# Three pieces a table in place of four in an embedding kernel that counts its lookups

### What does this kernel compute?

```python
pooled = jax.vmap(lambda tab, ix: jnp.take(tab, ix, axis=0).sum(axis=1))(tables, indices)
x = _mlp(dense_x, bot, sigmoid_last=False)
Tcat = jnp.concatenate([x[:, None, :], jnp.transpose(pooled, (1, 0, 2))], axis=1)
Z = jnp.einsum('bim,bjm->bij', Tcat, Tcat)
li, lj = jnp.tril_indices(ni, k=-1)
R = jnp.concatenate([x, Z[:, li, lj]], axis=1)
return _mlp(R, top, sigmoid_last=True)
```

### Which lines change?

Each of the 22 counted tables is cut into three pieces of 35, 35 and 28 rows in place of four of 28, 28, 28 and 14. The piece made on ScalarE is still number 2, which is now the last one and still has 28 rows. The slots of the high and low parts, of the absolute sums and of the five steps of the bound are set anew: for most tables the matmul of the bound, the maximum behind it and the exponent stand one slot later than before, as does the scale; for the second table the row maximum keeps its slot and the matmul goes from slot 3 to 4; the third table has slots of its own. The first table's last load no longer waits for an earlier one. In the tail, 8 in place of 14 of the 16 early matmuls of the top MLP's first layer stand ahead of the last products and 8 behind them; the layer's last step takes all columns at once in place of two halves of the columns.

```diff
--- before.py
+++ after.py
@@ -38,7 +38,7 @@
 LANES = 2
 UG = 5
 FIELDS = 3
-PIECES = (28, 28, 28, 14)
+PIECES = (35, 35, 28)
 HI_ON_ACT = (2,)
 
 SUMS = 4
@@ -328,33 +328,35 @@
         summed_slot = [-(-FIRST_ROW[q + 1] // ROWS_PER_UNIT) - 1 for q in range(NP)]
 
 
-        hi_slot = {3: 0, 6: 1, 8: 2, UNITS: 3}
-        lo_slot = {4: 0, 7: 1, UNITS: 2, UNITS + 1: 3}
-        second_hi_slot = {4: 0, 6: 1, 8: 2}
-        second_lo_slot = {5: 0, 7: 1}
+        hi_slot = {4: 0, 7: 1, UNITS: 2}
+        lo_slot = {5: 0, 8: 1, UNITS + 1: 2}
         assert all(slot > summed_slot[q] for slot, q in hi_slot.items()) and len(hi_slot) == len(lo_slot) == NP
         HI_BEFORE, LO_BEFORE = sum(s < UNITS for s in hi_slot), sum(s < UNITS for s in lo_slot)
 
         ONEHOT_LEAD = 3
         FIRST_PAIRS = (ONEHOT_LEAD + 1) // 2
 
-        abs_slot = {0: 0, 2: 1, 4: 2, 6: 3}
+        abs_slot = {2: 0, 4: 1, 6: 2}
         MAX_PIECE, MAX_TABLES = 1, 2
-        head_abs_after = {3: 2, 4: 3}
+        head_abs_after = {4: 2}
         HEAD_SPREAD_AFTER = 5
-        first_abs_slot = {0: (1, 2), 1: (1, 3), 3: (2, 0), 6: (2, 1), 7: (2, 2), 8: (2, 3)}
+        first_abs_slot = {0: (1, 2), 3: (2, 0), 5: (2, 1), 7: (2, 2)}
         DENSE_PERIOD, DENSE_SLOT = 2, 5
 
-        ROWMAX_SLOT, SPREAD_SLOT, TOP_SLOT, EXP_SLOT, SCALE_SLOT = 8, UNITS, UNITS + 1, UNITS + 1, UNITS + 2
-
-        early_slot = {ROWMAX_SLOT: 2, SPREAD_SLOT: 3, TOP_SLOT: 4, EXP_SLOT: 4, SCALE_SLOT: 4}
+        ROWMAX, SPREAD, TOP, EXP, SCALE = BOUND_STEPS = range(5)
+        second_table, third_table = (2, 4, 4, 4, 4), (9, 10, 11, 11, 11)
+        later_table = (8, 10, 11, 11, 12)
+
+        def bound_slot(step, table):
+
+            own = (second_table, third_table)[table - 1] if table < 3 else later_table
+            return UNITS * max(0, table - 2) + own[step]
+
+        bound_at = {(step, bound_slot(step, table)): table for step in BOUND_STEPS for table in range(1, C)}
+        assert len(bound_at) == len(BOUND_STEPS) * (C - 1)
 
         def bound_table(step, t, u):
-
-            if t == 0 and u == early_slot[step]:
-                return 1
-            table = t + 2 if u == step else t + 1 if t > 0 and u + UNITS == step else C
-            return table if table < C else None
+            return bound_at.get((step, UNITS * t + u))
 
 
         LO_TAKE_SLOT, POOL_SLOT = 1, 4
@@ -456,10 +458,8 @@
                 sp.wait_ge(chunk_loaded[0][0], 16)
                 sp.dma_start(idx[:, EARLY_TABLES * PG:], count_idx).then_inc(idx_in, 16)
                 load_chunk(0, 2)
-                sp.wait_ge(chunk_loaded[0][1], 16)
-                load_chunk(0, 3)
                 for q in range(NP):
-                    sp.wait_ge(chunk_loaded[q // 2][2 + q if q < 2 else q - 2], 16)
+                    sp.wait_ge(chunk_loaded[q // 2][(q + 1) % NP], 16)
                     load_chunk(1, q)
                 sp.dma_start(look[:, :, :], look_idx).then_inc(look_in, 16)
                 sp.dma_start(top_cols[:, :], top_small).then_inc(top_in, 16)
@@ -494,7 +494,7 @@
                         load_feats(written_after[t - 1])
                     for q in range(NP):
                         load_chunk(t, q)
-                        if q == 2 and t in written_after:
+                        if q == 1 and t in written_after:
                             keep_products(written_after[t])
                 if C - 1 in written_after:
                     load_feats(written_after[C - 1])
@@ -660,17 +660,11 @@
                     nc.tensor.matmul(banks[m][:, 0:B], wt0[own, k, m * P:(m + 1) * P], feats[own, k, :],
                                      start=(k == 0), stop=False)
 
-                def first_top_end(m, half):
-
-                    def own(columns):
-                        return columns.rearrange("p (z a y) -> p a z y", a=2, y=OCTETS // 2)[:, half]
-
+                def first_top_end(m):
                     for k in (CHUNKS - 2, CHUNKS - 1):
-                        last = nc.tensor.matmul(own(banks[m][:, 0:B]), wt0[:, k, m * P:(m + 1) * P],
-                                                own(feats[:, k, :]), start=False,
-                                                stop=(half == 1 and k == CHUNKS - 1))
-                    if half == 1:
-                        last.then_inc(top_mm, 1)
+                        last = nc.tensor.matmul(banks[m][:, 0:B], wt0[:, k, m * P:(m + 1) * P], feats[:, k, :],
+                                                start=False, stop=(k == CHUNKS - 1))
+                    last.then_inc(top_mm, 1)
 
                 def bottom(i):
                     m, terms = bot_steps[i]
@@ -697,7 +691,7 @@
                     for u in range(UNITS):
                         if t + 1 < C:
                             count_unit(t + 1, u)
-                        table = bound_table(SPREAD_SLOT, t, u)
+                        table = bound_table(SPREAD, t, u)
                         if table:
                             spread_max(table)
                         if u == BAG_TURN_SLOT and t in bag_in:
@@ -712,21 +706,18 @@
                 pe.wait_ge(feats_loaded, 16 * (FCH - 2))
                 early_top = [(m, k) for m in range(M1) for k in range(CHUNKS - 2)]
 
-                n0, n1 = len(early_top) * 13 // 20, len(early_top) * 18 // 20
-                for m, k in early_top[:n0]:
-                    first_top(m, k)
-                for m, k in early_top[n0:n1]:
+                before_slots = len(early_top) // 2
+                for m, k in early_top[:before_slots]:
                     first_top(m, k)
                 pe.wait_ge(slots_set, FCH)
                 last_grams(0)
                 last_grams(1)
-                for m, k in early_top[n1:]:
+                for m, k in early_top[before_slots:]:
                     first_top(m, k)
-                for half in range(2):
-                    pe.wait_ge(feats_act, half + 1)
-                    pe.wait_ge(feats_dve, half + 1)
-                    for m in range(M1):
-                        first_top_end(m, half)
+                pe.wait_ge(feats_act, 2)
+                pe.wait_ge(feats_dve, 2)
+                for m in range(M1):
+                    first_top_end(m)
                 for k in range(M1):
                     pe.wait_ge(top_act, k + 1)
                     for m in range(M2):
@@ -849,8 +840,8 @@
                             unpack_unit(t + 1, u)
                         if hi_slot.get(u + UNITS) in HI_ON_ACT:
                             make_hi(t, hi_slot[u + UNITS])
-                        if t + 1 < C and (hi_slot if t > 0 else second_hi_slot).get(u) in HI_ON_ACT:
-                            make_hi(t + 1, (hi_slot if t > 0 else second_hi_slot)[u])
+                        if t + 1 < C and hi_slot.get(u) in HI_ON_ACT:
+                            make_hi(t + 1, hi_slot[u])
                         if t == 0 and u in first_abs_slot:
                             sum_abs(*first_abs_slot[u])
                         if t > 0 and t + 2 < C and u in abs_slot:
@@ -1013,7 +1004,7 @@
                     dve.wait_ge(grams_ready, 2 * (FCH - 2) + half + 1)
                     copy_pairs(nc.vector.tensor_copy, half, (2, 3), feats_dve)
 
-                bound_steps = [(ROWMAX_SLOT, max_rows), (TOP_SLOT, max_all), (EXP_SLOT, take_exp), (SCALE_SLOT, make_scale)]
+                bound_steps = [(ROWMAX, max_rows), (TOP, max_all), (EXP, take_exp), (SCALE, make_scale)]
                 place_lookups(0, range(EARLY_TABLES))
                 dve.wait_ge(consts_ready, 2 + 2 * HALVES)
                 weight_columns(0)
@@ -1054,13 +1045,12 @@
                             weight_columns(t + 2)
                         if u + UNITS in hi_slot and hi_slot[u + UNITS] not in HI_ON_ACT:
                             make_hi(t, hi_slot[u + UNITS])
-                        hi_at, lo_at = (hi_slot, lo_slot) if t > 0 else (second_hi_slot, second_lo_slot)
-                        if t + 1 < C and u in hi_at and hi_at[u] not in HI_ON_ACT:
-                            make_hi(t + 1, hi_at[u])
+                        if t + 1 < C and u in hi_slot and hi_slot[u] not in HI_ON_ACT:
+                            make_hi(t + 1, hi_slot[u])
                         if u + UNITS in lo_slot:
                             make_lo(t, lo_slot[u + UNITS])
-                        if t + 1 < C and u in lo_at:
-                            make_lo(t + 1, lo_at[u])
+                        if t + 1 < C and u in lo_slot:
+                            make_lo(t + 1, lo_slot[u])
                         if t > 0 and u == POOL_SLOT:
                             pool_bags(t - 1)
                         if u == BAG_SUM_SLOT and t in bag_in:
```

### What does the profiler show before the change?

One profiled execution on the slowest core, in us unless ns is written; L12 is line 12 of the kernel. 1 busy time (PEld: TensorE's weight loads), 2 busy tenths in 40 slices (PEclk: granted clock), 3 DMA queues, 4 the chain that ended last, 5 costly groups with the idle time before them and its releaser, 6 DMA issues.

```text
span 471.5 us, 11708 instructions; the slowest of 8 cores (467.3 to 471.5 us)
## 1 busy us (share of the span) xinstructions
PE 410.0 (87%) x4468; PEld 309.4 (66%) x4468; DVE 425.4 (90%) x630; ACT 419.8 (89%) x495; POOL 322.0 (68%) x176
## 2 busy tenths in 40 slices
PE   1886699889997979998898988899898999899997
PEld 1553466567765658775677656676566877667785
DVE  6799499999999999999999999999999999999332
ACT  3886979999999999999999999999999999997134
POOL 7007677767787888888857877888798766786000
PEclk9997979999999979999999999999998999999999
DMA  7796556665766766656856677567677674616000
GB/s 196 234 301 205 167 134 173 201 211 158 219 169 160 203 180 189 210 162 161 233 151 204 176 206 213 168 186 186 156 210 177 202 211 144 178 15 193 2 1 1
DMA packets 40788, 80.70 MB, mean 171 GB/s; under 512 B 28302, under 2 KB 28431, under 8 KB 40604
## 3 DMA queue, kind: packets, MB, share of 16 engines
q1 hardware_dynamic: 21276, 74.69, 49.5%
q0 software_dynamic: 19456, 5.25, 11.4%
HBM read 79.56 MB, written 0.36 MB: 170 GB/s over the span
## 4 chain that ended last, share of the span: by engine, by line
DVE 28%; ACT 24%; PE 24%; issue 20%; DMA 3%; SPq 0%; DVEq 0%; ACTq 0%
PE ps L592 15%; ACT absolute L757 10%; DVE parts L987 9%; ACT counts L748 9%; DVE onehot_p L937 5%; DVE onehot_c L945 5%; DVE parts L978 3%; PE ps L578 3%; DMA raw_first<-counted 3%; ACT parts L764 2%; PE ps L639 2%; PE ps L660 2%; DVE newest L999 2%; DVE feats L431 1%; ACT staging L806 1%
## 5 line engine op out<-in xcount | busy, mean ns | idle before, releaser
L526 POOL DMA_INDIRECT rows<-table,look x160 | 313.4, 1959 | 108.7 <-issue 67.2
L592 PE MATMUL ps<-counts,parts 128*128 128x256 fp8e3 x2156 | 286.5, 281 | 0.0
L748 ACT CAST counts<-ps 128x990 int32<-128x990 f32 (+1 forms) x198 | 220.2, 1146 | 13.5 <-PE ps L578 9.5
L592 PEld LDWEIGHTS ps<-counts,parts 128*128 128x128 f16 x2156 | 197.3, 98 | 50.6 <-issue 0.3
L578 PE MATMUL ps<-onehot_c,onehot_p 60*128 60x99 bf16 x1892 | 81.1, 212 | 28.6 <-ACT counts L748 17.4
L578 PEld LDWEIGHTS ps<-onehot_c,onehot_p 60*128 60x128 bf16 x1892 | 50.7, 97 | 64.5 <-ACT counts L748 34.2
L987 DVE SCALAR_TENSOR_TENSOR parts<-raw_first,coef,parts 128x1792 f16<-128x1792 f32 (+1 forms) x44 | 81.4, 1851 | 2.0 <-ACT parts L764 1.6
L987 DVE SCALAR_TENSOR_TENSOR parts<-raw_last,coef,parts 128x1792 f16<-128x1792 f32 (+1 forms) x44 | 81.3, 1850 | 1.5 <-ACT parts L764 1.1
L937 DVE TENSOR_TENSOR onehot_p<-iota_by_lane,place 128x1280 bf16<-128x1280 bf16 (+1 forms) x110 | 80.9, 736 | 0.7
L757 ACT ACTIVATE absolute<-raw_first 128x1792 bf16<-128x1792 f32 (+1 forms) x43 | 65.1, 1515 | 7.8 <-DMA raw_first<-counted 7.6
L945 DVE TENSOR_TENSOR onehot_c<-column_c,weighted_s 128x990 bf16<-128x990 bf16 (+1 forms) x110 | 66.4, 604 | 0.0
(11 more groups left out here) (62 smaller groups left out, 188.8 us busy)
## 6 DMA issues: line engine op xcount, KB each, us to landing
raw_first<-counted SPq DMA_DIRECT2D x33, 896.0 KB
raw_last<-counted SPq DMA_DIRECT2D x33, 896.0 KB
raw_first<-counted SPq DMA_DIRECT2D x11, 448.0 KB
raw_last<-counted SPq DMA_DIRECT2D x11, 448.0 KB
rows<-table,look POOLq DMA_INDIRECT x160
wt<-w_top SPq DMA_DIRECT2D x1, 1536.0 KB, 8.1
bottom_cols<-bottom_rest SPq DMA_DIRECT2D x1, 579.5 KB
wt<-w_top SPq DMA_DIRECT2D x1, 512.0 KB, 9.7
```

The costliest lines, as they stand in the source:

```text
L526: nc.gpsimd.indirect_dma_start(rows[:, n % RING, l % SUMS, :], None, tables[n // TILES], bass.IndirectOffsetOnAxis(ap=look[:, n, l:l + 1]. ...
L592: mm = nc.tensor.matmul(acc[t % 2][:, 0:B], parts[:, j, :], count_bytes[t % 2][:, j % COLS, 0:B, j // COLS], start=(j == 0), stop=(j == SP ...
L748: nc.scalar.copy(counts[t % 2][:, :, u * UG * GS:(u * UG + g) * GS].rearrange("p c (g h s) -> p h g c s", h=HALVES, s=HS), unit_ps[n % 2][ ...
```

### What were the times without the change?

| | before |
|---|---|
| time, median of 3 runs | 471.63 us (471.51 to 471.76) |
| the profiled execution's own time | 473.05 us |
| its slowest core, the one shown (core 3) | span 471.5 us |
| busy: TensorE, VectorE, ScalarE, GpSimd | 410.0, 425.4, 419.8, 322.0 us |
| chain that ended last, by engine | VectorE 28%, ScalarE 24%, TensorE 24%, issue 20%, DMA 3% |
| high part on VectorE, median over 28 rows and over 14 rows | 1.14 and 0.67 us |
| high part on ScalarE, 28 rows | 1.79 us |
| TensorE idle before the bound's matmul (`spread_max`) | 21.1 us in 17 waits, for VectorE's row maximum |
| read from HBM | 79.56 MB, 170 GB/s over the span |

### What was predicted before the run?

The prediction took ScalarE and VectorE together to bound the kernel from about 100 us on. It summed 471.6 - 4 (fewer operations) + 0 (head) - 0.5 (tail) to about 467 us, range 463.0 to 470.3.

### Did it help?

Change in run time: +8.5%.

The changed kernel takes 511.88 us (median of 4 runs, 511.48 to 513.03) against 471.69 us for the kernel before in the same session: a ratio of 1.0854, 95% interval 1.0832 to 1.0875, 40 us slower. The forecast was 467 us.

A forecast was written before the change was run, and what follows sets the result against it.

The forecast's parts named there:

- ScalarE and VectorE bound the kernel together: From about 100 us on: in a 50 us stretch ScalarE is busy 49.8 us, VectorE 49.0, TensorE 43.8.
- What goes is the fixed cost of one operation: Rows per table stay 98, so fewer pieces save only fixed costs: ScalarE 0.26 us, VectorE 0.50 us a table.
- The term of 0.26 us a table: ScalarE's fixed cost of one absolute-value pass, over about 19 periods with both engines full: 4.9 us gained, 4 kept.
- The head: Piece 1's maximum about 2 us later, third table's row maximum winning about 2 us back: net 0.
- The tail: Copies about 3 us forward, but six more matmuls after the products and an unhalved last step: net 0.5 us less.
- The way to the other side: Coarser pieces make ScalarE or VectorE wait each period, 0.4 us a table, 8 us, giving 475; slower had chance 0.10.

### Why was the prediction wrong?

**The main cause.** The kernel became 40 us slower (511.88 against 471.69 us) because 35 is odd. VectorE splits each piece of a table into a high float16 part, a scaled copy, and a low part, what is left. The high part's source is one run in memory and its destination has as many rows of 64 as the piece. With 28 rows it took 1.16 us, with 35 rows 2.54 us, 44 times in the run, on an engine that was already busy 98% of the steady stretch. The same 2240 elements at the fast rate took 1.46 us on average and 1.38 at best, so the odd count is 44 x (2.54 - 1.46) = 48 us of VectorE's time; its busy time was 470.6 us with the slow operation and 423.3 with the fast one. Three runs show that it is the count and not the size: the changed kernel with the same 35-row operation written with an outermost count of 2 did it in 1.46 us and took 481.6 us; with pieces of 34 and 36 rows it did them in 1.38 and 1.54 us and took 480.6 us; and the kernel before, with two of its pieces changed from 28 and 28 rows to 29 and 27 and nothing else, took 2.14 and 2.00 us for them and 508.3 us in all, against 472.6.

The Trainium skill, in "VectorE: DVE Perf Modes", section "Mode 2×_2P — use both read ports for one tensor", says that an operation with one source in SBUF delivers two results a cycle by reading the two halves of the outermost dimension at once, if that dimension is even, or odd and equal for source and destination. The traces agree on the even and the odd case: 0.65 ns an element at 28 rows, 1.13 to 1.16 ns at 35, 29 and 27. They do not settle odd and equal: a run with 35 rows outermost on both sides changed the innermost step as well and took 5.6 us an operation.

**Step by step.**

- "ScalarE and VectorE bound the kernel together": right for the kernel before (49.8 and 49.0 of 50 us busy). It left out GpSimd, which set the time of the kernel with larger pieces as soon as VectorE was fast again (see the second miss).
- "What goes is the fixed cost of one operation": this is the step that failed. It assumed that the time of an operation is a fixed part and a rate that stays with the shape. It was so for ScalarE's absolute values (2.07 us at 35 rows, 2.06 by the line through 14 and 28 rows) and for VectorE's low part (2.55 against 2.52). For the high part the same line, through 0.67 us at 14 rows and 1.14 at 28, gives 1.38 us, and 2.54 was measured. Both sizes on the line were even, and the trace of the kernel before has no odd one.
- The term of 0.26 us a table, about 4 us in all, for fewer operations was of the right kind. With the high part's rate kept and four fewer lookups gathered, the changed kernel took 465.6 us against 471.9, 6.3 us less, where the forecast had 4.6; leaving out the same lookups in the kernel before changed nothing (ratio 0.9988). The 6.3 us are those of the whole change. Less the 1.2 us of the tail and with the 0.3 us that the head lost (both below), about 5 us are left for the stretch between, where the forecast worked out 4.9 and kept 4. That is an estimate: the term was not measured by itself, and the mean granted clock was 0.99 in place of 0.98.
- The head was forecast as 2 us lost against 2 us won. It came true where the high part was fast. The load that VectorE's maximum over the first table's second piece waits for came later in the changed kernel and the maximum was longer: over the eight cores it started at 15.55 us on average in place of 13.85 and took 2.49 us in place of 2.02, so it ended 2.2 us later. The idle 5.8 us before the third table's row maximum went, and with the even pattern that maximum started at 56.9 us on average, with pieces of 34 and 36 rows at 56.6, against 56.5 before: 0 to 0.3 us lost. In the changed kernel itself it started at 60.8, as the slow high parts lie ahead of it.
- The tail was forecast as 0.5 us less. From the start of ScalarE's last low part to its last instruction it went from 25.6 to 24.4 us, 1.2 us less, and the copies of the last products came 3.0 us forward, as said.
- The way to the other side was named as waits in each period for a load, a sum or the bound. The kernel did come out slower, but not by waits of VectorE, which was busy 49.3 of 50 us in the steady stretch. The cost was in an operation itself.

**The second miss.** Had the high part stayed fast, the kernel would still not have come to 467 us. With the high part's pattern of even outermost count and nothing else changed it took 481.6 us, because GpSimd's chain of 160 gathers (the indirect DMAs of the four tables that are not counted) then ended last: VectorE stood 8 to 15 us in front of the sums of gathered rows. In the kernel before, that chain had some slack: a gather took 1.93 to 1.97 us on average by core, the last one ended at 432.8 us, and its sum was due at 437.5. With the even pattern a gather took 2.16 to 2.21 us, over the eight cores 0.23 us more, or 37 us over 160 gathers. The idle time that GpSimd had spent in front of its gathers took part of that (108.7 us before, 86.3 with the even pattern on their slowest cores), the slack of about 5 us at the end went, and VectorE waited for the rest. Taking a fifth of the gathers away took the waits away and gave 465.6 us.

Why a gather takes longer can be read from the timeline, core 4 of the run with the even pattern:

```profile
410.38 2.54 DVE L981 SCALAR_TENSOR_TENSOR parts<-raw_first,coef,parts 128x2240 f16<-128x2240 f32 x1
410.61 3.74 POOL L526 DMA_INDIRECT rows<-table,look  x1 [0.30 <-issue]
...
425.95 1.38 DVE L971 TENSOR_SCALAR parts<-raw_last,coef 128x2240 f16<-128x2240 f32 x1
427.24 0.92 DVE L993 SCALAR_TENSOR_TENSOR newest<-ps,coef,lo_part 64x128 f32<-64x128 f32 x2
427.75 1.55 POOL L526 DMA_INDIRECT rows<-table,look  x1 [0.30 <-issue]
```

A gather that starts inside a low part ends about 1.4 us after the low part does (410.38 + 2.54 = 412.92, and 410.61 + 3.74 = 414.35), and the one at 427.75, which starts outside of the low and high parts, takes 1.55 us. With the high part it depends on its rate. In the kernel before, a gather that starts inside a fast high part is held in the same way (the high part ends at 426.61, the gather at 428.03):

```profile
425.46 1.15 DVE L978 TENSOR_SCALAR parts<-raw_last,coef 128x1792 f16<-128x1792 f32 x1
425.80 2.23 POOL L526 DMA_INDIRECT rows<-table,look  x1 [0.27 <-issue]
```

In the changed kernel one that starts inside a slow high part is not, and is over before it:

```profile
171.94 2.54 DVE L969 TENSOR_SCALAR parts<-raw_last,coef 128x2240 f16<-128x2240 f32 x1
172.46 1.54 POOL L526 DMA_INDIRECT rows<-table,look  x1 [1.59 <-ACT counts L739]
```

Over all eight cores, the gathers that started inside a high part took 1.83 us in the kernel before and 1.42 in the changed one. This fits that the gathers of the changed kernel were quick (1.86 to 1.91 us on average by core) although its low parts are longer, and that its repair slowed them down. What the larger pieces add sits in the gathers that started inside a low part: 2.15 us on average in the kernel before, whose low part takes 2.08 us over 28 rows, and 2.87 with the even pattern, whose low part takes 2.55 over 35; all others took 1.79 and 1.72. With pieces of 29 and 27 rows, whose high parts are slow too, the means ran from 1.77 to 1.95 us by core, which is not clear of the kernel before on every core.

The Trainium skill, in "GPSIMD Engine Reference", section "1. Specifications", says that GpSimd's access to SBUF is shared with VectorE and contends with VectorE's instructions that use two ports or have two SBUF inputs. The traces agree: the low part has two inputs in SBUF and holds the gathers, the high part has one and holds them when it is fast and not when it takes 2.54 us. The 5.6 us operation held them too:

```profile
298.28 5.79 POOL L526 DMA_INDIRECT rows<-table,look  x1 [0.30 <-issue]
298.43 5.81 DVE L971 TENSOR_SCALAR parts<-raw_first,coef 128x2240 f16<-128x2240 f32 x1
```

So the gathers speak for two ports in use there, with 35 rows outermost on both sides, and for another cost that made it slow; no run here shows that by itself.

### What carries over to other kernels?

Before a tile size is changed, look at what each operation's pattern is once dimensions that touch are merged (here the source's 35 rows became one run, the destination's did not), and keep the outermost count of source and destination even for one-source VectorE operations in SBUF; a line through two durations says nothing of a size with another parity. The repair is a rewritten pattern, or a cut at an even row. It brought the kernel here from 511.9 to 481.6 us and not below the 472 us of the four pieces, so the three pieces pay only if the gathers are relieved too. When two full engines are relieved together, ask which third one ends next: GpSimd stood idle for 108.7 us in front of its gathers in the kernel before, and its slack at the end was 5 us.

### What did the runs show of the hardware?

- A one-source VectorE scale from float32 to float16 in SBUF took 1.16 us for 28 rows of 64, 2.00 us for 27 and 2.14 us for 29. For 35 rows it took 2.54 us; a reordered pattern of the same 2240 elements took 1.46 us (1.38 at best) with an outermost count of 2 and 32 elements side by side, and 5.6 us with an innermost step of 32 elements, 2.5 ns an element.
- A gather on GpSimd that started while VectorE ran a two-input operation in SBUF, or a one-source one at the fast rate, ended up to 1.4 us after it (low part over at 412.92 us, gather at 414.35; fast high part over at 426.61, gather at 428.03). Started inside the same one-source operation at the slow rate, a gather took 1.54 us and was over before it. So repairing VectorE's operation made the gathers slower: 1.86 to 1.91 us on average by core before the repair, 2.16 to 2.21 after it.
